# Full-depth second rank product, a later turn of P1 and a later rounding of A1 in a stacked LoRA kernel

**Profiler page.** The page is one execution under the profiler, slowest core; times in us unless marked ns, Lnnn a source line. Parts: engine busy times, 40 slices in busy tenths (PEclk is TensorE's granted clock), DMA queues, the critical chain, the costliest instruction groups (busy, mean ns, idle before and its releaser), DMA issues.

```text
span 115.6 us, 1689 instructions
## 1 busy us (share of the span) xinstructions
PE 105.0 (91%) x483; PEld 75.7 (65%) x483; DVE 63.4 (55%) x109; ACT 42.0 (36%) x91; POOL 21.9 (19%) x28
## 2 busy tenths in 40 slices
PE   1994999999998939999799999999999999999880
PEld 1993888886587734866565675775775774778550
DVE  1328993934886008281899199199198243322421
ACT  4039467753142082170722432422422521320310
POOL 6003800000300061022040060070070040310400
PEclk9999999999999999999999999999999999999999
DMA  2999999395669981589570738210300202102022
GB/s 64 327 368 340 314 263 293 43 356 89 114 143 385 212 333 50 176 291 394 155 303 0 275 99 315 108 28 18 100 18 36 88 12 96 40 6 91 0 91 91
DMA packets 19742, 18.86 MB, mean 163 GB/s; under 512 B 11126, under 2 KB 11254, under 8 KB 19734
## 3 DMA queue, kind: packets, MB, share of 16 engines
q1 hardware_dynamic: 19542, 18.23, 49.5%
q0 software_dynamic: 192, 0.53, 1.8%
HBM read 16.66 MB, written 2.10 MB: 162 GB/s over the span
## 4 chain that ended last, share of the span: by engine, by line
PE 59%; SPq 24%; issue 6%; DMA 6%; DVE 2%; ACT 2%; DVEq 0%
PE ps_a L518 21%; PE ps_o L562 19%; SPq L238 6%; PE ps_t L382 6%; SPq L244 4%; DMA idx_sb<-in_itok_B_dram 3%; SPq L242 3%; PE ps_o L571 3%; SPq L216 3%; SPq L249 3%; PE ps_l L534 2%; SPq L226 2%; DMA a_in<-in_L_cond_lora_A_dram 2%; PE ps_o L569 2%; PE ps_s L547 2%
## 5 line engine op out<-in xcount | busy, mean ns | idle before, releaser
L327 POOL TENSOR_TENSOR g1t_lo<-v_whole,g1t_lo 64x512 fp32r<-64x512 f32 x8 | 13.0, 1626 | 52.7 <-ACT g1t_lo L699 52.7
L518 PE MATMUL ps_a<-m_raw,xt 128*128 128x512 f32 x48 | 21.7, 594 | 0.0
L562 PE MATMUL ps_o<-g_hi,g1t_hi 128*128 128x512 f32 x64 | 20.5, 402 | 0.0
L812 DVE SCALAR_TENSOR_TENSOR m_raw<-m_raw,coeff,w0t 128x1024 f32<-128x1024 int32 x12 | 17.1, 1448 | 2.1 <-DMA m_raw<-in_mask_Bx4096x_ik_dram 2.1
L518 PEld LDWEIGHTS ps_a<-m_raw,xt 128*128 128x128 f32 x48 | 8.7, 190 | 8.7 <-issue 8.4
L562 PEld LDWEIGHTS ps_o<-g_hi,g1t_hi 128*128 128x128 f32 x64 | 11.4, 189 | 2.2 <-issue 0.2
L562 PE MATMUL ps_o<-g_lo,g1t_hi 128*128 128x512 f32 x32 | 12.6, 393 | 0.0
L861 DVE SCALAR_TENSOR_TENSOR lw<-ps_s,beta,lw 64x128 fp32r<-64x128 f32 x8 | 2.9, 357 | 17.1 <-ACT lw L712 17.1
L663 ACT ACTIVATE g1t_hi<-ps_t 128x512 fp32r<-128x512 f32 x8 | 4.8, 597 | 17.6 <-PE ps_t L382 17.6
L655 ACT ACTIVATE xt<-ps_t 128x512 f32<-128x512 f32 x8 | 4.8, 602 | 14.5 <-PE ps_t L382 14.3
L868 DVE TENSOR_TENSOR out_sb<-ps_o,b_sb 128x512 f32<-128x512 f32 x8 | 5.5, 684 | 5.5 <-PE ps_o L571 5.5
(11 more groups left out here) (139 smaller groups left out, 165.5 us busy)
## 6 DMA issues: line engine op xcount, KB each, us to landing
m_raw<-in_mask_Bx4096x_ik_dram SPq DMA_DIRECT2D x12, 512.0 KB, 4.4
w_raw<-in_L_cond_W_dram SPq DMA_DIRECT2D x8, 256.0 KB, 4.8
x_in<-in_x_dram SPq DMA_DIRECT2D x4, 512.0 KB, 4.2
w_raw<-in_mask_Bx4096x_ik_dram SPq DMA_DIRECT2D x4, 512.0 KB, 6.7
out_dram<-out_sb SPq DMA_DIRECT2D x8, 256.0 KB, 2.1
w0t<-in_L_cond_W_dram SPq DMA_DIRECT2D x2, 512.0 KB, 5.5
b_sb<-in_L_cond_b_dram POOLq DMA_DIRECT2D x2, 256.0 KB, 5.1
a_in<-in_L_cond_lora_A_dram SPq DMA_DIRECT2D x8, 64.0 KB, 2.5
```

The costliest lines, as they stand in the source:

```text
L327: nc.gpsimd.tensor_tensor(v_lo[b % 2], v_whole[b % 2][0:RANK, :], v_hi[b % 2][0:RANK, :].bitcast(F32), ALU.subtract).then_inc(v_lo_done, 1)
L518: last = pe.matmul(ps_a[b % 2][:, :], xt[b % 2][:, c, :], raw[SLOT[b]][:, c, :], start=(c == 0), stop=(c == C - 1))
L562: pe.matmul(ps_o[b % 2][:, :], xb[:, c, h, :], g12[g][:, c, :], start=(c == 0 and h == 0 and g == 0), stop=False)
L812: dve.scalar_tensor_tensor(raw[SLOT[b]][:, part, :], raw[SLOT[b]][:, part, :].bitcast(I32), coeff2[:, b:b + 1], w0t[:, part, :], ALU.mult, ...
```

**Old kernel.**

| what | value |
|---|---|
| time, median of 3 (lowest to highest) | 119.29 us (118.75 to 119.87) |
| profiled execution, and its span | 117.43 us, 115.6 us |
| TensorE busy, of the span | 105.0 us, 91% |
| VectorE, ScalarE, GpSimd busy | 55%, 36%, 19% |
| TensorE waits, all that are listed | 2.6 (first constants), 1.7 (P1's data), 1.7 (`xr`), 0.8 (`z_sb`), 0.4 (`lw`), 0.3 (`g12t_lo`) us |
| one item's stretch in the middle, start of `first` to start of the next | 8.57 us (61.38 to 69.95 us) |
| one turn of x within the items, on the chain of waits | 0.44 us |
| one fold, start of fold 0 to start of fold 1 | 2.85 us (11.63 to 14.48 us) |
| P1's remainder on VectorE | 0.47 us (at 15.39 us) |
| first 16 filler transposes at 2.56 us; 6 at 11.00 us | 3.68 us; 0.87 us |

**Computes.**

```
x = x + L0(x)      # x @ W0^T + b0 + coeff_b * (x @ (2*mask_b - 1)),   x: [8, 128, 512] f32
x = x + L1(x)      # x @ W1^T + 0.5 * (x @ A1[i1_b]) @ B1^T            rank 32
x = x + L2(x)      # x @ W2^T + b2 + 2 * (x @ A2[i2_b]) @ B2[i2_b]^T   rank 16, one adapter per item
x = x + L3(x)      # (x @ B3[i3_b]^T) @ A3[i3_b]^T                     rank 16, one adapter per item
```

**Modification.**

`v_lo`, the remainder in the second rank product, gets 128 rows and not 64, and `lw` is multiplied with all its 128 rows in it. P1's turn moves from before fold 0 to after the turn of x for item 0, that is behind two folds, and its readers on ScalarE and VectorE move with it; there are other counts of filler transposes ahead of fold 0 and another order of rounding W2 and g1. ScalarE rounds A1 behind the rounding of y for item 0, no longer ahead of the copy of u3. `low(0)` moves ahead of `x3_sum` and the turn of y for item 1, with its readers. For the last two items a half of `second` stands ahead of `ranks(B - 2)`.

```diff
-    groups = [("g1", 0), ("g1", 1), ("p1", 0), ("x", 0), ("g12", 0), ("x", 1), ...
+    groups = [("g1", 0), ("g1", 1), ("x", 0), ("p1", 0), ("g12", 0), ("x", 1), ...
...
-        v_lo = [g1t[1][0:RANK, 2 + i, :] for i in range(2)]
+        v_lo = [g1t[1][:, 2 + i, :] for i in range(2)]
...
-                nc.gpsimd.tensor_tensor(v_lo[b % 2], v_whole[b % 2][0:RANK, :], v_hi[b % 2][0:RANK, :].bitcast(F32),
-                                        ALU.subtract).then_inc(v_lo_done, 1)
+                nc.gpsimd.tensor_tensor(v_lo[b % 2], v_whole[b % 2][:, :], v_hi[b % 2].bitcast(F32), ALU.subtract).then_inc(v_lo_done, 1)
...
                 pe.wait_ge(v_lo_done, b + 1)
-                pe.matmul(ps_o[b % 2][:, :], lw[b % 2][0:RANK, :], v_lo[b % 2], start=False, stop=True)\
+                pe.matmul(ps_o[b % 2][:, :], lw[b % 2][:, :], v_lo[b % 2], start=False, stop=True)\
...
-            keep_busy(16)
-            g1_turn(0)
-            g1_turn(1)
-            keep_busy(4)
-            g1_turn(2)
-            g1_turn(3)
-            pe.wait_ge(p1_arrived, 16)
-            turn(("p1", 0), [p1_in[:, d * P:(d + 1) * P] for d in range(C)])
-            keep_busy(6)
+            keep_busy(10)
+            for c in range(C):
+                g1_turn(c)
+            keep_busy(12)
             fold(0)
             fold(1)
             x_turn(0)
+            pe.wait_ge(p1_arrived, 16)
+            turn(("p1", 0), [p1_in[:, d * P:(d + 1) * P] for d in range(C)])
             fold(2)
...
             first(2)
+            low(0)
             x3_sum()
             y_turn(1)
-            low(0)
...
             low(B - 1)
+            second(B - 1, HALVES[0])
             ranks(B - 2)
-            second(B - 1, HALVES[0])
...
# ScalarE
-            g1_round(0)
-            for d in range(C):
-                w2_round(d)
-            for c in range(1, C):
+            for c in range(C - 1):
                 g1_round(c)
-            (P1's rounding)
+            w2_round(0)
+            w2_round(1)
+            g1_round(3)
+            w2_round(2)
+            w2_round(3)
...
             x_keep(0)
+            (P1's rounding)
             x_sum(1)
...
             act.activation(x2s[:, :], ps_s[:, 0:P], ACT.Copy, scale=2.0).then_inc(x2_kept, 1)
-            act.wait_ge(a1_arrived, 16 * B)
-            act.activation(ust[:, :, 0:R1]..., a1_in..., ACT.Copy).then_inc(a1_hi, 1)
             act.wait_ge(u3_ready, 1)
             act.activation(u3t[:, :], ps_l[:, :], ACT.Copy).then_inc(u3t_done, 1)
...
             y_round(0)
+            act.wait_ge(a1_arrived, 16 * B)
+            act.activation(ust[:, :, 0:R1]..., a1_in..., ACT.Copy).then_inc(a1_hi, 1)
...
             v_round(0)
+            z_take(0)
             y_round(1)
-            z_take(0)
...
# VectorE
+            turned_rest("g1", 0, g1t)
             diagonal(2, 0)
             diagonal(2, 1)
-            turned_rest("g1", 0, g1t)
+            turned_rest("g1", 1, g1t)
             diagonal(2, 2)
             diagonal(2, 3)
             for d in range(C):
                 w2_rest(d)
-            for c in range(1, C):
-                turned_rest("g1", c, g1t)
-            (P1's remainder, then its release of ps_t)
+            turned_rest("g1", 2, g1t)
+            turned_rest("g1", 3, g1t)
...
             e_build(0, 0)
             g12_rest(1)
+            (P1's remainder, then its release of ps_t)
             e_build(0, 1)
...
+            z_add(0)
             y_rest(1)
-            z_add(0)
             e_build(3, 0)
-            e_build(3, 1)
             for b in range(2, B):
                 low_rest(b - 2)
                 x1_take(b)
+                if b == 2:
+                    e_build(3, 1)
```

More of the change, by code:

```diff
@@ L35, in lora_stack_kernel @@
     XR = 2 * P + 2
-    groups = [("g1", 0), ("g1", 1), ("p1", 0), ("x", 0), ("g12", 0), ("x", 1), ("g12", 1), ("g12", 2), ("g12", 3),
+    groups = [("g1", 0), ("g1", 1), ("x", 0), ("p1", 0), ("g12", 0), ("x", 1), ("g12", 1), ("g12", 2), ("g12", 3),
               ("q1", 0), ("p2", 0), ("u2", 0), ("y", 0), ("x", 2), ("u3", 0), ("y", 1)]
@@ L713, in low_round @@
                                bias=beta[:, b:b + 1]).then_inc(l_hi, 1)
-            g1_round(0)
-            for d in range(C):
-                w2_round(d)
-            for c in range(1, C):
+            for c in range(C - 1):
                 g1_round(c)
-            t, _ = turned(("p1", 0))
-            act.activation(p1t[0][:, :, 0::2, :], t[:, :, 0:R1].unsqueeze(2).broadcast_to([P, C, 2, R1]), ACT.Copy,
-                           scale=0.5).then_inc(tr_hi["p1"], 1)
+            w2_round(0)
[3 more added lines that the diff above has]
+            w2_round(3)
             act.wait_ge(coeff_in, 16)
@@ L728, in _ @@
             x_keep(0)
+            t, _ = turned(("p1", 0))
+            act.activation(p1t[0][:, :, 0::2, :], t[:, :, 0:R1].unsqueeze(2).broadcast_to([P, C, 2, R1]), ACT.Copy,
+                           scale=0.5).then_inc(tr_hi["p1"], 1)
             x_sum(1)
@@ L747, in _ @@
             act.activation(x2s[:, :], ps_s[:, 0:P], ACT.Copy, scale=2.0).then_inc(x2_kept, 1)
-            act.wait_ge(a1_arrived, 16 * B)
-            act.activation(ust[:, :, 0:R1].rearrange("p (c b) r -> p c b r", b=B),
-                           a1_in[:, :, :, :].rearrange("p b c r -> p c b r"), ACT.Copy).then_inc(a1_hi, 1)
             act.wait_ge(u3_ready, 1)
@@ L760, in _ @@
             y_round(0)
+            act.wait_ge(a1_arrived, 16 * B)
+            act.activation(ust[:, :, 0:R1].rearrange("p (c b) r -> p c b r", b=B),
+                           a1_in[:, :, :, :].rearrange("p b c r -> p c b r"), ACT.Copy).then_inc(a1_hi, 1)
             act.wait_ge(xt_ready, 1)
@@ L908, in _ @@
             g12_rest(1)
+            t, free = turned(("p1", 0))
+            dve.wait_ge(tr_hi["p1"], 1)
+            for g in (0, 2):
+                last = dve.scalar_tensor_tensor(p1t[1][:, :, g, :], t[:, :, 0:R1], 0.5, p1t[0][:, :, g, :].bitcast(F32),
+                                                ALU.mult, ALU.subtract)
+            last.then_inc(free, 1)
             e_build(0, 1)
```

**Forecast.** TensorE was taken to bound the kernel from the folds to the end, busy 91%. The terms -2.2 - 1.5 - 0.8 - 0.4 + 0.75 gave -4.15 us, so 115.2 us from 119.29, range 113.8 to 117.0.

**Effect.** New time over old: 0.949, so faster.

| what | before | after |
|---|---|---|
| time, median (lowest to highest), 10 executions each | 119.43 us (117.93 to 120.28) | 113.39 us (112.28 to 114.45) |
| ratio, 95% interval | | 0.949 (0.944 to 0.955) |
| profiled execution, span | 117.43 us, 115.6 us | 114.02 us, 112.1 us |
| TensorE busy | 105.0 us, 91% | 102.9 us, 92% |
| granted clock, mean of the profiled execution | 1.000 | 1.000 |

The profiled executions differ by only 3.4 us: that of the kernel before is one of its quickest, that of the changed kernel one of its slower ones. The ratios leave out executions more than 1.5% above a kernel's fastest; in the kernel before these are mostly executions in which the granted clock fell, so medians of all executions stand beside the ratios.

The account below looks back on a forecast made before the run.

Parts of the forecast that it names:

- the price of A1's rounding: ScalarE's rounding ahead of the copies that free `ps_t`: moved back, TensorE's 1.7 us wait for `xr` leaves 0.2, 1.5 us less.
- three terms: Full-depth rank product 2.2 us less for eight items, the wait for `z_sb` 0.8 less, that for `lw` 0.4 less.
- The full-depth rank product: Second rank product at 128 rows, with the transposes behind it: about 0.28 us less per item, 2.2 for eight.
- `low(0)` and the last items' order: `low(0)` ahead of y's turn removes 0.8 us of waiting for `z_sb`; the half of `second` covers 0.4 for `lw`.
- P1's later turn: Ahead of item 1's turn of x: VectorE releases P1's buffer only after the second fold's remainder, 0.75 us later.
- What fold 0 won by its earlier start: At fold 0: whatever an earlier start may win is lost in P1's wait, as the mask's arrival holds VectorE.
- The rival, a slow rate through two folds: Fewer fillers and a gap keep TensorE slow through two folds: 2 x 2.85 us more, 120.8 us; slower given 0.03.

**Why the gain was larger than forecast.**

**The main cause of the measured outcome.** Two things made the kernel 6.04 us faster (119.43 to 113.39 us). One is A1's rounding taken out of TensorE's way: with that move alone the kernel before went from 119.40 to 116.12 us, 3.3 us by the medians. The other is less and better covered work of TensorE behind the point, near 43 us, where item 1's first product begins (x of item 1 with its mask-built matrix, the work that follows the folds and the adapters' products): 68.58 us of the span remain from there, where 72.43 remained, 3.85 us less. Against these stands a loss of about 1.1 us ahead of that point, put down mostly to P1's later turn. It wasn't measured by itself: it is 113.39 less 112.27, the time that the two gains would leave if they simply add up (116.12 - 3.85).

**Step that failed: the price of A1's rounding.** It was forecast at 1.5 us, from the 1.7 us that TensorE waited in the trace; alone it brought 3.3. That trace is of an execution with a granted clock of 1.0 and 117.43 us, while the sum was taken from the median of 119.29 us. In 15 of 20 executions of the kernel before, in two groups on two chips, the mean clock is 0.986 or below. In one more such execution, the only one that was traced, A1's data came 0.9 us later, TensorE waited 2.8 us, the clock was at 0.50 between about 44 and 47.5 us, item 1's first product took 5.30 us and not 3.60, and the execution took 120.11 us. That is 2.7 us above the first trace, 0.9 from the later data and 1.7 from the clock. So the wait carried a second cost that the trace at hand didn't show, and the move of A1's rounding removed both: the clock stayed at 0.994 or above with that move alone, and at 0.996 or above in twelve executions of the changed kernel. With TensorE kept at work through the wait by 14 transposes, nine of ten executions stayed at 0.995 or above, where ten of thirteen of the kernel before had 0.986 or below. With A1's data asked for later, TensorE waited 3.1 us and all four executions had 0.986 or below; the trace has the same slow product of 5.30 us behind the wait.

How the 3.3 us divide is an estimate. The kernel before's median execution beside that run (119.40 us) had a span of 117.5 us and a clock of 0.985. If 72.43 us lie behind the start of item 1's first product, as in its undisturbed traces, and one fall costs 1.7, this start was at 43.4 us; with A1's rounding late it was at 41.86. So about 1.5 us are the wait itself, as forecast, and 1.7 the clock. The size is not sharp: by the ratio of that run, 0.981 (0.970 to 0.993), the move was worth 2.2 us (0.9 to 3.6).

The Trainium skill, "TensorE: Matmul & The Clock Gate", section "HAM oscillation — how this bites in real kernels", tells of matmul work that starts cold again because TensorE had waited for a transfer. This case's trace agrees: TensorE was idle for 2.80 us behind A1's data, and its clock then fell to 0.50, which is 1.2 GHz.

Compared at a clock of 0.998 or above, the forecast's sum holds. The kernel before has a median of 117.67 us in the seven such executions whose clock is told here (116.94, 117.11, 117.43, 117.67, 117.67, 118.04, 118.67), and the changed kernel 113.39: 4.3 us, where 4.15 were forecast. This agreement is partly luck: the work behind the start of item 1's first product gave 3.85 us where 3.4 were forecast for its three terms, and the loss ahead of it was 1.1 where 0.75 was forecast.

**The full-depth rank product: right, and too small.** Forecast were 2.2 us for eight items, from a product that took 0.43 us beside one of 0.24. Alone it saved 2.62 us from the start of item 1's first product on (72.43 to 69.81), 0.33 for each item: 0.20 in the product itself (0.43 to 0.23), 0.14 in the transposes that follow (0.58 to 0.44). The forecast named both and took 0.28. The Trainium skill, "TensorEngine Tiling (Array Packing)", section "Key Properties", says that a change of the tiling mode drains TensorE. The trace agrees in so far as both the product of 64 rows and the full-depth work behind it took longer, by 0.20 and 0.14 us; whether a 64-row product is such a change, and the drain itself, no run here shows.

**`low(0)` and the last items' order: right.** Forecast were 0.8 and 0.4 us, for two waits. Both are gone from the changed kernel's waits, and from the start of item 1's first product 68.58 us remain, against 69.81 with the full-depth product alone: 1.23 us. The two were not tried apart from each other.

**P1's later turn: right in kind, too small.** A loss of 0.75 us was forecast, as VectorE releases P1's buffer only behind the mask's arrival and the remainder of the second fold; the rows it was worked out from give 0.70 (21.12 + 0.47 - 20.89). In the changed kernel's trace TensorE waits 1.4 us there, and the turn of x for item 1 began at 22.70 us, 1.81 later than in the trace of before. Of these, 1.03 are the mask, which let VectorE go at 20.27 and not at 19.24 in these two executions. So the loss varies with the mask's arrival, which the forecast took from one trace. With P1's remainder taken ahead of the mask the wait is gone, a new one of 0.5 us stands in its place, which also begins with the mask's arrival, and the median was 112.65 us, but the intervals overlap. What fold 0 won by its earlier start was lost, as forecast, but for the most part inside fold 0 and not in P1's wait: it began 2.05 us earlier (9.58 and 11.63) and the next fold only 0.34 (14.14 and 14.48), with new waits of 0.5 and 0.3 us for the rounded W2 and its remainder. The part of the start other than P1's turn wasn't tried alone.

**The rival, a slow rate through two folds, didn't occur.** In the changed kernel the 12 fillers ahead of the first fold took 1.47 us, 0.12 each, where the first 10 took 2.39, 0.24 each, and the second fold took 2.76 us (14.14 to 16.90), against 2.72 before. The granted clock alone wouldn't settle it, as it reads 1.00 during the first fillers too.

**What stays open.** Some executions of the kernel before have a mean clock of 0.971 or 0.972. That is twice the loss of the traced fall; where the second part lies, no trace shows. With A1's wait filled by 14 transposes one execution of ten still had 0.985. That filling lowered the median from 119.61 to 118.34 us, but its ratio, 1.000 (0.995 to 1.005), shows no gain. Why the clock falls in one execution and not in another isn't shown either: where TensorE stood still in the executions that weren't traced, and how long, is not known.

**What to carry to other kernels.**

An idle stretch of TensorE can cost more than its own length: look at the granted clock of every execution, not only of the profiled one, before a wait is priced. If the profiled execution is clearly faster than the median, as here by 1.6% (117.43 and 119.29 us), the trace may lack something that the median has, and a gain worked out from that trace shouldn't be subtracted from that median. A copy that waits for late data belongs behind the copies that free buffers for TensorE, as far as its own result is needed later: its arrival can then vary without holding up the rest.

**What the runs showed of the hardware that was not expected.**

The clock fell behind idle times of 2.8 and 3.1 us, and not behind those of 1.5 to 1.7 us at the same place in four other traces. Nor did it fall behind 2.4 us near 9 to 11.5 us in the kernel with 14 transposes in A1's wait: the fold that follows ran at the same rate as before (four products in 1.08 us). These few traces set no limit between the two. Each traced fall cost 1.7 us: the product behind it took 5.30 us in place of 3.60, and the mean clock of the execution dropped to 0.986.

By the profile's rough spans GpSimd took as long for 128 rows of the remainder as for 64: 1632 ns and 1626 ns on average, over eight each.
